# Each routed output row of a mixture-of-experts layer gets its own row in DRAM and is summed in the last pass

### What does this kernel compute?

```
x = hidden_states.reshape(T, h)                    # T = 8192 tokens, h = 256
aff = jax.nn.sigmoid(jnp.dot(x, Wr) + br)          # 32 experts
top_v, top_i = jax.lax.top_k(aff, K)               # K = 8
top_w = top_v / (jnp.sum(top_v, axis=-1, keepdims=True) + 1e-09)
w_full = jnp.zeros((T, e_total)).at[jnp.arange(T)[:, None], top_i].set(top_w)
shared = jnp.dot(silu(jnp.dot(x, Wg_s) + bg_s) * (jnp.dot(x, Wu_s) + bu_s), Wd_s) + bd_s
gate = silu(jnp.einsum('th,ehi->eti', x, Wg) + bg[:, None, :])
up = jnp.einsum('th,ehi->eti', x, Wu) + bu[:, None, :]
down = jnp.einsum('eti,eih->eth', gate * up, Wd) + bd[:, None, :]
routed = jnp.einsum('te,eth->th', w_full, down)
ffn = shared + routed                              # then x + gb * ffn
```

### Which lines change?

- There is no accumulator any more. A DRAM tensor `yk` has 8 rows for each token (65536 rows of 1 KB, and 1024 for padding); sparse writes each scaled row, without adding, to row 8 × token + rank of this expert among the token's 8. Post no longer clears accumulators.
- Post finds the rank with a scan over the mask and stores 32 destinations in each row of the lists beside the 32 weights, so a row has 320 floats in place of 292. Sparse picks weight and destination with one multiply and one reduce.
- In sparse, ScalarE scales the first two row blocks of a tile and VectorE the last two (ScalarE scaled all four).
- Final loads the 8 rows of each token (4 MB for 512 tokens, where two accumulators were 1 MB); VectorE sums three of the four row blocks with a reduce, GpSimd the fourth with three adds.

```diff
-TRASH = TOPK * P
+FIRST = TOPK
 PAGE = 2 * BLK
-RW = D + E + 4
-WCOL, IDCOL = D, D + E
+RW = D + 2 * E
+WCOL, TOCOL = D, D + E
 NTILE = 160
-SPARE = TRASH + NTILE * PAGE
+SPARE = FIRST + NTILE * PAGE
...
-            def clear_acc(b):
-
-                for k in range(2):
-                    sp.dma_start(d["acc"][k][bass.ds(b * BLK, BLK)].rearrange("(p a) n -> p (a n)", p=P),
-                                 zero[:, :]).then_inc(acc_zero, 16)
-
...
-                nc.vector.tensor_copy(hrow[u][:, :, IDCOL:IDCOL + 1].bitcast(I32), idf[:, :].unsqueeze(2))\
-                    .then_inc(rowed, 1)
-                dve.wait_ge(rowed, at(b * ROWED + 3))
-                nc.vector.tensor_scalar_add(idf[:, :], idf[:, :], float(T)).then_inc(rowed, 1)
...
-                        nc.vector.match_replace(rest[:, t, :], top[:, t, :], aff[:, t, :], 0.0).then_inc(routed, 1)
+                        nc.vector.match_replace(rest[:, t, :], top[:, t, :], aff[:, t, :], -1.0).then_inc(routed, 1)
                     ready(2 + 2 * TT)
-                    nc.vector.tensor_tensor(sel[:, :, :], aff[:, :, :], rest[:, :, :], ALU.subtract)\
+                    dve.wait_ge(placed, at(b * PLACED))
+                    nc.vector.tensor_scalar(msk[:, :, :], rest[:, :, :], 0.0, None, ALU.is_lt).then_inc(placed, 1)
+                    dve.wait_ge(placed, at(b * PLACED + 1))
+                    dve.sem_inc(settled, 1)
+                    nc.vector.tensor_tensor_scan(rank[:, :, :].rearrange("p t e -> p (t e)"), ones[:, :],
+                                                 msk[:, :, :].rearrange("p t e -> p (t e)"), 0.0, ALU.mult, ALU.add)\
+                        .then_inc(placed, 1)
+                    nc.vector.tensor_tensor(sel[:, :, :], aff[:, :, :], msk[:, :, :], ALU.mult)\
                         .then_inc(routed, 1)
...
+                    dve.wait_ge(placed, at(b * PLACED + 2))
+                    nc.vector.tensor_tensor(hrow[u][:, :, TOCOL:TOCOL + E], rank[:, :, :],
+                                            idf[:, :].unsqueeze(2).to_broadcast([P, TT, E]),
+                                            ALU.add).then_inc(rowed, 1)
+                    dve.wait_ge(rowed, at(b * ROWED + 4))
+                    nc.vector.tensor_scalar_add(idf[:, :], idf[:, :], float(TOPK * T)).then_inc(rowed, 1)
...
-                pool.wait_ge(scaled, at(TT * n + TT))
+                pool.wait_ge(scaled, at(2 * n + 2))
+                pool.wait_ge(rescaled, at(2 * n + 2))
                 pool.sem_inc(settled, 1)
                 for t in range(TT):
                     nc.gpsimd.indirect_dma_start(
-                        d["acc"][j % 2], bass.IndirectOffsetOnAxis(ap=ids[j][:, t:t + 1], axis=0),
-                        y[j][:, t, :], None, compute_op=ALU.add).then_inc(added[j % 2], 16)
+                        d["yk"], bass.IndirectOffsetOnAxis(ap=ids[j][:, t:t + 1], axis=0),
+                        y[j][:, t, :], None).then_inc(added[j % 2], 16)
 
             def confirm(k, uses):
 
...
-                    for t in range(TT):
-                        act.wait_ge(summed, at(2 * n + t // 2 + 1))
+                    for t in range(2):
+                        act.wait_ge(summed, at(2 * n + 1))
                         nc.scalar.activation(y[j][:, t, :], p_y[t // 2][:, t % 2 * D:t % 2 * D + D], ACT.Copy,
-                                             scale=weight[j][:, t:t + 1]).then_inc(scaled, 1)
+                                             scale=weight[j][:, t, 0:1]).then_inc(scaled, 1)
 
...
-                nc.vector.tensor_tensor(chosen[j][:, :, :], xr[j][:, :, WCOL:WCOL + E],
-                                        mine[j][:, :].unsqueeze(1).to_broadcast([P, TT, E]), ALU.mult)\
+                nc.vector.tensor_tensor(chosen[j][:, :, :, :], xr[j][:, :, WCOL:WCOL + 2 * E]
+                                        .rearrange("p t (k e) -> p t k e", k=2),
+                                        mine[j][:, :].unsqueeze(1).unsqueeze(1).to_broadcast([P, TT, 2, E]), ALU.mult)\
                     .then_inc(selected, 1)
                 dve.wait_ge(selected, at(n + 1))
...
-            def name(n, j, uses):
-
-                dve.wait_ge(x_in[j], dma_at(uses))
+            def name(n, j, odd):
+
+                dve.wait_ge(picked, at(n + 1))
                 dve.wait_ge(landed, at(n - 3))
-                nc.vector.tensor_copy(ids[j][:, :].unsqueeze(2), xr[j][:, :, IDCOL:IDCOL + 1].bitcast(I32))\
-                    .then_inc(named, 1)
+                if j % 2 == 0:
+                    nc.vector.tensor_copy(ids[j][:, :], weight[j][:, :, 1]).then_inc(named, 1)
+                else:
+                    nc.vector.tensor_scalar(spare[:, :], weight[j][:, :, 1], float(TOPK * B * T), float(BLK),
+                                            ALU.is_ge, ALU.mult).then_inc(aside, 1)
+                    dve.wait_ge(aside, at(odd + 1))
+                    nc.vector.tensor_tensor(ids[j][:, :], weight[j][:, :, 1], spare[:, :], ALU.add).then_inc(named, 1)
...
-                    name(n + 1, (j + 1) % RING, turn + (1 if j < 3 else 2))
+                    dve.wait_ge(summed, at(2 * n + 2))
+                    dve.wait_ge(landed, at(n - 3))
+                    dve.wait_ge(picked, at(n + 1))
+                    for t in range(2, TT):
+                        nc.vector.tensor_scalar(y[j][:, t, :], p_y[1][:, t % 2 * D:t % 2 * D + D], weight[j][:, t, 0:1],
+                                                None, ALU.mult).then_inc(rescaled, 1)
+                    name(n + 1, (j + 1) % RING, turn * 2 + j // 2)
                     pick(n + 2, (j + 2) % RING, turn + (1 if j < 2 else 2))
...
-                    pe.wait_ge(scaled, at(TT * (n - 1) + t // 2 * 2 + 2))
+                    pe.wait_ge(rescaled if t // 2 else scaled, at(2 * (n - 1) + 2))
...
-                for k in range(2):
-                    sp.dma_start(acc[k][u][:, :, :], d["acc"][k][bass.ds(b * T, T)]
-                                 .rearrange("(t p) n -> p t n", p=P)).then_inc(acc_in[u], 16)
+                sp.dma_start(yk[u][:, :, :], d["yk"][bass.ds(b * (TOPK * T), TOPK * T)]
+                             .rearrange("(t p k) n -> p t (k n)", p=P, k=TOPK)).then_inc(acc_in[u], 16)
...
-                    nc.gpsimd.tensor_tensor(both[u][:, :, :], acc[0][u][:, :, :], acc[1][u][:, :, :],
-                                            ALU.add).then_inc(merged, 1)
+                    src = yk[u][:, TT - 1, :]
+                    for k, (dst, src) in enumerate(((half[:, :], src), (quarter[:, :], half[:, :]),
+                                                    (both[u][:, TT - 1, :], quarter[:, :]))):
+                        width = TOPK * D >> (k + 1)
+                        pool.wait_ge(merged, at(3 * b + k))
+                        nc.gpsimd.tensor_tensor(dst, src[:, 0:width], src[:, width:2 * width],
+                                                ALU.add).then_inc(merged, 1)
...
-                dve.wait_ge(merged, at(b + 1))
+                dve.wait_ge(acc_in[u], dma_at(ACC_LOADS * n))
+                dve.wait_ge(totalled, at(2 * b - 2))
+                nc.vector.tensor_reduce(both[u][:, 0:BY_DVE, :], yk[u][:, 0:BY_DVE, :]
+                                        .rearrange("p t (k n) -> p t n k", k=TOPK), mybir.AxisListType.X, ALU.add)\
+                    .then_inc(gathered, 1)
+                dve.wait_ge(gathered, at(b + 1))
                 dve.wait_ge(scale_done, at(2 * b))
                 for i in range(2):
                     two = slice(2 * i, 2 * i + 2)
+                    if i:
+                        dve.wait_ge(merged, at(3 * b + 3))
                     dve.wait_ge(summed, at(2 * b + i + 1))
                     nc.vector.tensor_tensor(total[:, two, :], p_o[u][i][:, :].rearrange("p (t n) -> p t n", n=D),
                                             both[u][:, two, :], ALU.add).then_inc(totalled, 1)
-                dve.wait_ge(acc_in[u], dma_at(ACC_LOADS * n))
...
-        d["acc"] = [dram(f"acc{k}", (B * T + BLK, D)) for k in range(2)]
+        d["yk"] = dram("yk", (B * T * TOPK + 2 * BLK, D))
...
-    a["idc"] = (p[:, None] + P * np.arange(TT)[None, :]).astype(np.float32)
+    a["idc"] = (TOPK * p[:, None] + TOPK * (P - 1) * np.arange(TT)[None, :] - 1).astype(np.float32)
```

More of the change, by code:

```diff
@@ L1042, in build_post @@
         best = sb("po_best", [P, TT, TOPK])
-        trash = sb("po_trash", [P, TOPK])
+        rank = sb("po_rank", [P, TT, E])
         idx = [sb(f"po_idx{u}", [P, TT, TOPK], I32) for u in range(2)]
         idf = sb("po_idf", [P, TT])
-        zero = sb("po_zero", [P, BLK * D // P])
         fill, page, last, owner = d["fill"], d["page"], d["last"], d["owner"]
@@ L1070, in build_post @@
         row_in = [sem("po_row_in0"), sem("po_row_in1")]
-        const_set, cleared, acc_zero = sem("po_const_set"), sem("po_cleared"), sem("po_acc_zero")
+        const_set, cleared = sem("po_const_set"), sem("po_cleared")
```

(69 more changed lines are left out.)

10 lines of the change are left out of this document (1 added, 9 removed).

### Where does the old version spend its time?

How to read it: one execution, slowest core, us unless ns; L and a number is a source line. 1 busy time by engine, 2 the same in 40 slices (tenths; PEclk the granted TensorE clock), 3 DMA queues, 4 the chain that set the end, 5 groups by cost and what they waited for, 6 DMA issues and landing times. The chain is left out here.

```text
span 5139.2 us, 88265 instructions
## 1 busy us (share of the span) xinstructions
PE 4011.4 (78%) x23281; PEld 2875.3 (56%) x23281; DVE 2497.3 (49%) x6102; ACT 2425.2 (47%) x4369; POOL 2637.6 (51%) x2297
## 2 busy tenths in 40 slices
PE   5776999999999999999997544331577777777745
PEld 4554666565666666666664544331466666666634
DVE  3663444444444444444443554541455555555545
ACT  0333656666566665666664000000455555555511
POOL 0004434343344333443432477775488888888844
PEclk7897989999899998999998555565798989888967
DMA  4798999999999999999998455554898999989966
GB/s 124 239 313 234 276 274 280 277 284 277 276 278 277 279 278 276 282 278 280 279 279 247 166 200 199 202 197 169 246 199 190 196 195 194 196 189 197 196 191 215
DMA packets 906854, 1210.97 MB, mean 236 GB/s; under 512 B 79288, under 2 KB 761689, under 8 KB 906684
## 3 DMA queue, kind: packets, MB, share of 16 engines
q1 hardware_dynamic: 789900, 1049.80, 67.0%
q0 software_dynamic: 116736, 160.51, 16.6%
q10 hardware_dynamic: 176, 0.20, 0.0%
HBM read 623.48 MB, written 586.73 MB: 235 GB/s over the span
## 5 line engine op out<-in xcount | busy, mean ns | idle before, releaser
L858 DVE CUSTOM_DVE_ANT_0 at_scores<-at_bS,at_CS 128x512 f32<-128x512 f32 x1030 | 712.1, 691 | 1220.4 <-PE at_bS L917 1217.9
L1645 POOL DMA_INDIRECT acc<-sx_y,sx_ids x640 | 1035.3, 1618 | 303.4 <-issue 195.9
L814 ACT ACTIVATE at_probs<-at_scores,at_negmax 128x512 f32<-128x512 f32 x1030 | 744.0, 722 | 876.8 <-DVE at_negmax L858 872.6
L787 POOL TENSOR_TENSOR at_tri_val<-at_tri,at_genC 128x384 f32<-128x384 f32 x260 | 216.5, 833 | 1391.0 <-DVE at_genC L847 1390.8
L961 PE MATMUL at_bX<-at_probsT,at_val 128*32 128x256 f32 (+1 forms) x4096 | 651.4, 397 | 4.6 <-ACT at_probsT L822 3.4
L926 PE MATMUL at_bT<-at_ident,at_probs 128*128 128x128 f32 x4112 | 636.2, 279 | 0.0
L822 ACT ACTIVATE at_probsT<-at_bT 128x512 f32<-128x512 f32 x1028 | 598.8, 582 | 0.0
L1188 POOL DMA_INDIRECT rows<-po_hrow,po_idx x512 | 509.6, 995 | 154.4 <-issue 153.5
L1814 PE MATMUL sx_px<-sx_ident,sx_xr 128*128 128x128 f32 x1296 | 226.1, 322 | 412.7 <-DVE sx_xlo L1735 271.6
L917 PE MATMUL at_bS<-at_ident,at_PS 128*128 128x128 f32 x2575 | 521.7, 302 | 0.0
L926 PEld LDWEIGHTS at_bT<-at_ident,at_probs 128*128 128x128 f32 x4112 | 498.0, 144 | 0.4 <-issue 0.4
(11 more groups left out here) (277 smaller groups left out, 7446.0 us busy)
## 6 DMA issues: line engine op xcount, KB each, us to landing
scrC<-at_genC SPq DMA_DIRECT2D x260, 512.0 KB, 4.8
scrP<-at_genP SPq DMA_DIRECT2D x260, 512.0 KB, 5.6
sx_xr<-rows SPq DMA_DIRECT2D x164, 584.0 KB, 5.3
at_CS<-scrC SPq DMA_DIRECT2D x518, 160.0 KB, 3.2
at_PS<-scrP SPq DMA_DIRECT2D x518, 160.0 KB, 3.7
at_CS<-scrC SPq DMA_DIRECT2D x259, 256.0 KB, 3.5
at_PS<-scrP SPq DMA_DIRECT2D x259, 256.0 KB, 4.2
sx_raw<-in_wexp SPq DMA_DIRECT2D x164, 385.0 KB, 6.2
```

The costliest lines, as they stand in the source:

```text
L814: nc.scalar.activation(probs[t % 2][:, :], scores[t % 2][:, :], ACT.Exp, bias=negmax[:, qb:qb + 1], scale=-1.0).then_inc(exped, 1)
L858: nc.vector.tensor_tensor_reduce(out=scores[t % 2][:, :], in0=b_S[t % 2][:, :], in1=CS[n % NB][:, qb, :], scale=-SCALE, scalar=BIG, op0=AL ...
L1645: nc.gpsimd.indirect_dma_start(d["acc"][j % 2], bass.IndirectOffsetOnAxis(ap=ids[j][:, t:t + 1], axis=0), y[j][:, t, :], None, compute_op= ...
```

### What were the times without the change?

| | |
|---|---|
| median of 3 runs | 5148.38 us (5136.89 to 5169.08) |
| the profiled execution, its own time | 5141.04 us |
| its span | 5139.2 us |
| TensorE (PE) busy | 4011.4 us (78%) |
| GpSimd (POOL) busy | 2637.6 us (51%) |
| VectorE (DVE) busy | 2497.3 us (49%) |
| ScalarE (ACT) busy | 2425.2 us (47%) |
| first and last indirect DMA of post, start | 2884.9 and 3562.6 us |
| first and last indirect DMA of sparse, start | 3656.5 and 4900.8 us |
| first and last merge of the two accumulators in final, start | 4921.3 and 5117.7 us |

### Faster or slower?

The kernel now needs 3.8% less time.

The changed kernel takes 4955.47 us (median of 4 runs, 4948.83 to 4961.07) against 5147.3 us for the kernel before (4 runs). The ratio is 0.9621, with a 95% interval of 0.9588 to 0.9655: 3.8% faster, 192 us.

The account below looks back on a forecast made before the run. The prediction had GpSimd bound sparse, with TensorE next: 215 us saved there, 107 us given back in final's passes and 8 us by its longer first and last loads, -100 us in sum, so 5045 us (range 4965 to 5135 us).

Parts of the forecast that it names:

- What bounds the sparse stage: Sparse before the change: GpSimd's four adding DMAs fill a 7.7 us tile, with DMA close behind at 0.91.
- The next limit and its size: Sparse after the change: TensorE is next at 5.9 us, a tile takes 6.35 us, and 160 tiles save about 215 us.
- VectorE's and ScalarE's shares: Sparse: VectorE has 4.3 us a tile and gets under 1 us more; no gain is counted from sharing the scaling.
- The last pass: Final: loads at 331 GB/s make a pass 20 us, 107 us more over 16 passes; longer first and last loads add 8.
- Post: Post: stays bound by GpSimd's plain issues and changes by nothing that counts.

### Why was the prediction wrong?

The main cause of the 192 us is the cost on GpSimd of issuing an indirect DMA that adds. It took 1.55 us with 0.30 us ahead of the next, four times a tile, and so set a tile of 512 rows in the sparse stage to 7.78 us; a plain one takes 0.96 us, and the tile fell to 5.70 us, 332 us over 160 tiles. With the adding taken out of the kernel before and nothing else changed, the kernel took 4816 us in place of 5143 us (one run), with a tile of 5.66 us. With six plain DMAs a tile in the changed kernel in place of four, the tile went back up to 7.91 us (one run). The last pass, which now loads and sums eight rows for each token, gave 135 us back.

- **What bounds the sparse stage (right).** The prediction named GpSimd and not the DMA engines, which were at 0.91. With rows of half the length in the kernel before, the adding queue's share of the DMA engines fell from 51.8% to 33.9%, and the tile only to 7.65 us.
- **The next limit and its size (wrong, and the step that failed).** The prediction took TensorE's 5.9 us a tile from the kernel before as the next limit, put 0.45 us on top without a reason and came to 6.35 us, a saving of 215 us. Measured were 5.70 us and 332 us: 104 us of the difference are the tile after the change, the other 13 us the tile before it, 7.78 us where the prediction counted 7.7 us. The 5.9 us had been read at a mean granted clock of 0.90 of 2.4 GHz, and the wait that the change removes was what held the clock down. In the kernel before TensorE stood still for up to 4.0 us at a time, waiting for a chain that GpSimd held up; in the changed one for up to 1.3 us, at a clock of 1.00, and the same matmuls take 5.35 us a tile (856.18 us over 160 tiles, where the kernel before has 945.65 us, 5.9 us a tile). The waits view of 3900 to 4100 us (total, times, longest), before and then after:

```profile
DVE sx_ids L1780 <- POOLq L1652: 77.6, 22, 5.6
...
PE sx_px L1814 <- DVE sx_xlo L1735: 46.2, 20, 4.0
```

```profile
PE sx_px L1822 <- DVE sx_xlo L1729: 7.6, 18, 1.3
```

  The first of these lines is the link to GpSimd: VectorE stood for 77.6 of 200 us until GpSimd's queue had confirmed an earlier tile, and TensorE then waited for VectorE. What a standstill costs shows in the kernel before, in the same eight transposes behind one (the idle time ahead is in brackets) and a tile later, and in the windows view of the matmuls that follow each:

```profile
4006.02 1.97 PE L1814 MATMUL sx_px<-sx_ident,sx_xr 128*128 128x128 f32 x8 [3.18 <-DVE sx_xlo L1735]
...
4013.83 1.03 PE L1814 MATMUL sx_px<-sx_ident,sx_xr 128*128 128x128 f32 x8
```

```profile
4006.40:4010.40 4.00, 4.00 (x15) 3.42 (x14) 3.60 (x9) 3.06 (x7) 3.39 (x3) 0.50 0.97 232
4014.40:4018.40 4.00, 4.00 (x25) 3.47 (x24) 1.34 (x2) 3.16 (x8) 3.39 (x3) 1.00 1.08 246
```

  So the mean of 0.90 is a mixture of stretches at 1.2 GHz (0.50), with TensorE just out of a standstill, and at 2.4 GHz (1.00). With six plain DMAs a tile TensorE's matmuls are the same and it stands still for up to 4.8 us again; the clock fell back to 0.91 and the matmuls of a tile took 6.0 us. The clock thus is about 0.55 us of the 0.65 us that the estimate was off; what is left of the tile beside the matmuls is 0.35 us and not 0.45 us. The Trainium skill has a rule for this in "TensorE: Matmul & The Clock Gate", section "What's actually happening": "the default state is throttled, and activity releases the throttle." By that rule a TensorE that is fed more steadily also runs faster, and the runs agree: from 3900 to 4100 us the clock is 0.90 in the kernel before and 0.91 with six plain DMAs, where TensorE stands still for up to 4.0 and 4.8 us at a time, and 0.99 with the adding taken out and 1.00 in the changed kernel, where it does so for up to 1.9 and 1.3 us.
- **VectorE's and ScalarE's shares (right but for a size without effect).** The prediction had no gain from sharing the scaling between the two. With ScalarE scaling all four blocks again the kernel took 4953.33 us. VectorE got 1.1 us a tile more (4.3 to 5.4 us), where the prediction had under 1 us.
- **The last pass (near in size by luck, wrong in its reason).** The prediction had a pass of 20 us, set by its loads at 331 GB/s: 18 us and gaps. The pass takes 20.5 us, but the loads run at 386 GB/s while the queue is busy (59.04 MB in 76.5% of 200 us), so the 6.0 MB of a pass keep the DMA engines for 15.7 us. What sets the pass is a round trip through two buffers: the load of a pass is issued behind the store of the pass two before it, 17.0 us later it and the loads queued behind it have landed and the engines go on, and 23.3 us later the pass is stored, 41.0 us from store to store for two passes. Of the 23.3 us VectorE's sum over eight rows is 10.72 us, and the prediction left that sum out. With that sum cut by a third a pass takes 18.6 us. With half of the load it takes 19.5 us, which is the pace of VectorE's work by itself. A load time put too high and a sum put at nothing hid each other. The stage gave back 135 us where 115 us were forecast: GpSimd's first adds of two passes lie 20.7 us apart in place of 13.1 us, which over 15 passes is 114 us; the first one starts 18.1 us after the first load in place of 10.4 us; and from the last one to the end it is 35.0 us in place of 21.5 us, where the code also waits for loads that nobody uses, now of 4 MB where they were of 1 MB.
- **Post (right).** GpSimd's issues there kept their 995 to 997 ns. All that lies ahead of sparse came 8.7 us later, but with the same code ahead of it the first DMA of sparse started anywhere from 3654.5 to 3685.4 us in the variants of the changed kernel, so no run shows that the change costs this.

Together: -332 + 135 + 9 = -188 us in the profiled executions, against a forecast of -215 + 115 = -100 us. The sparse stage makes the miss, 117 us; the last pass took 20 us of it back.

What stays open is which engine holds the last 0.3 us of a sparse tile now (5.70 us with 5.35 us of matmuls). TensorE is busy for 96% of the stage and VectorE for 94%. GpSimd's four issues with their gaps need 4 x 1.26 = 5.0 us, and 5.4 us if the 0.3 us that each tile took on top with six of them come on top here too (an estimate), so GpSimd is not far behind. With VectorE relieved by 14 points the tile did not get shorter, and neither TensorE nor GpSimd was relieved in any run.

### What carries over to other kernels?

When a change takes away the wait that starves TensorE, its busy time per tile must be corrected too: a duration that was read at a granted clock of 0.90 shrinks when the engine is fed. Compare the clocks of two stages before carrying a duration from one to the other. Here the adding inside a DMA was paid on the engine that issues it, by the instruction and not by the byte, and a pass that sums plain rows later was cheaper although it reads four times the bytes. Of a new stage, add up each engine's instructions and not the bytes alone, and with two buffers add up the whole way from one store through the load to the store two passes later.

### What did the hardware show that was not expected?

- The issue of an indirect DMA of 128 rows costs GpSimd 0.96 us when it writes and 1.55 us when it adds, and 1.55 us also for rows of half the length. The Trainium skill, "DMA: Bandwidth & Descriptors", section "SWDGE vs HWDGE vs iDMA", says that an accumulation during a DMA can only be issued from GpSimd. The traces agree in so far as all adding DMAs are there; no run tried one from another engine.
- In the time that their packets took, adding DMAs moved 130 GB/s with rows of 1 KB (13.51 MB in 51.8% of 200 us) and 101 GB/s with rows of 512 B (6.82 MB in 33.9% of 200 us); plain ones with rows of 1 KB moved 379 GB/s (18.36 MB in 24.2%).
- A sum over eight values that lie 1 KB apart in a partition costs VectorE 1.69 ns for each further element read: 10716 ns for 6144 and 7259 ns for 4096. A sum over 32 neighbours costs 1.05 ns for each: in sparse, 420 ns for 256 elements and 286 ns for 128. The two differ in the distance and also in how many values go into one sum, 8 and 32, and no run tells which of these makes the difference. Two lines of the tile view, the changed kernel's and then that of the kernel before:

```profile
L1770 DVE TENSOR_REDUCE sx_weight<-sx_chosen x162: 419/420/422, 3658.5 to 4571.0; 128x8 f32<-128x256 f32 x162
```

```profile
L1773 DVE TENSOR_REDUCE sx_weight<-sx_chosen x162: 285/286/290, 3650.3 to 4885.3; 128x4 f32<-128x128 f32 x162
```

- In final, a subtraction of two SBUF tiles on VectorE takes 0.685 us where GpSimd does nothing (4592.9 us) and 1.7 us in the median, most of them beside GpSimd's additions (two in 3.42 us at 4708.97 us, beside additions from 4708.53 to 4714.62 us). Its own view in the changed kernel shows the spread (min/median/max). The reduce, which reads one tile and starts beside the same additions, stays within 10.69 to 10.76 us:

```profile
L2014 DVE TENSOR_TENSOR fi_hlo<-fi_h,fi_hhi x34: 685/1744/2825, 4592.9 to 4915.8; 128x512 fp32r<-128x512 f32 x34
```

  The Trainium skill, "GPSIMD Engine Reference", section "Specifications", has GpSimd's SBUF interfaces shared with VectorE, with contention for VectorE's instructions "in a 2-port perf mode or with two SBUF inputs". The traces agree for the instruction with two SBUF inputs, and for the reduce with one, which is not slowed.
